# Causal attention in a three-part transformer block: value products half a step later, the first head load earlier, and the causal mask of the maxima added by VectorE

## The edit

Four things. (1) The mask of the diagonal chunk is no longer added in PSUM by two products of an identity with a mask: VectorE's `tensor_tensor_reduce` reads the chunk and a mask tile in SBUF (`past`), adds them and takes the maximum in one instruction, writing the masked scores to a scratch tile. (2) The products of a duo with the values, in two halves of the query columns, come half a duo later: half 0 after the second score unit of the next duo, half 1 after the first one of the duo behind that; `d_probs` has six slots in place of four, and the copy and the transposes of the sums move along. (3) The stacks `q` and `k` live from the projection on, and the first pair is loaded from within it, in two halves of the tokens: the first once half of the tiles are stored, the second once all are. Both loads are issued in SyncE's queue behind its last step. (4) GpSimd fills `k` with ones during the projection, where VectorE and GpSimd had filled a half each in front of the attention.

```diff
@@ project_heads, SyncE; GpSimd has a memset of m.k in front of its steps
             stepped(sp, load, -1, NT)
+            sp.wait_ge(stacks_set, 1)
+            for half in range(2):
+                for slot in range(2):
+                    sp.wait_ge(parts_out[slot], 16 * (NT // 4) * (half + 1))
+                load_heads(nc, m, 0, 0, slice(half * S // 2, (half + 1) * S // 2))
             for slot in range(2):
                 sp.wait_ge(mid_out[slot], 16 * (NT // 2))
-                sp.wait_ge(parts_out[slot], 16 * (NT // 2))
...
@@ duo_items
-            items[duo + 2].append(("sums", g, False))
+            items[duo + 3].append(("sums", g, False))
...
-FREE_ST, FREE_PROBS, FREE_O = 2, 4, 1
+PROBS = 6
+FREE_ST, FREE_PROBS, FREE_O = 2, PROBS, 1
+def load_heads(nc, m, p, b, columns):
+    for i in range(2):
+        for stack, first, parts in ((m.q, 0, Q_PARTS), (m.k, D, K_PARTS)):
+            for n, part in enumerate(parts):
+                nc.sync.dma_start(stack[i * HALF + n * HD:i * HALF + (n + 1) * HD, b, columns].bitcast(F32),
+                                  m.parts_dram[part, bass.ds(first + (2 * p + i) * HD, HD), columns]).then_inc(m.stack_in[b], 16)
...
@@ causal_attention, TensorE: chunk
-                last = c == t // GT
                 for head in range(2):
-                    mm = nc.tensor.matmul(s_ps[:, (n + head) % BANKS, 0:w], q[rows(head, SROWS), b, t * P:(t + 1) * P],
-                                          k[rows(head, SROWS), b, c * GW:c * GW + w], start=True, stop=not last)
-                    if not last:
-                        mm.then_inc(s_made, 1)
-                if last:
-                    for head in range(2):
-                        nc.tensor.matmul(s_ps[:, (n + head) % BANKS, w - P:w], m.identb[:], m.cmask[:, 2],
-                                         start=False, stop=True).then_inc(s_made, 1)
+                    nc.tensor.matmul(s_ps[:, (n + head) % BANKS, 0:w], q[rows(head, SROWS), b, t * P:(t + 1) * P],
+                                     k[rows(head, SROWS), b, c * GW:c * GW + w], start=True, stop=True).then_inc(s_made, 1)
...
@@ TensorE: body
                             scores(p + 1, 1 - b, j)
-                        sum_values(p, b, duo, j)
+                        if j == 1:
+                            sum_values(p, b, duo, 0)
+                        elif duo > 0:
+                            sum_values(p, b, duo - 1, 1)
                     for which in items[2:]:
                         item(p, b, turn, which, more)
+                sum_values(p, b, NDUO - 1, 1)
                 item(p, b, turn, ("sums", NG - 1, False), more)
...
@@ ScalarE
-                    if n % 2 == 0 and n // 2 - 1 in GROUP_END:
+                    if n % 2 == 1 and n // 2 - 1 in GROUP_END:
                         copy_sums(p, GROUP_END[n // 2 - 1])
...
@@ VectorE: item
                     for head in range(2):
-                        dve.wait_ge(s_made, base + n + head + 1)
-                        nc.vector.tensor_reduce(chunk_max[:, g % 2, head, t % GT, c:c + 1], s_ps[:, (n + head) % BANKS, 0:w],
-                                                AX.X, ALU.max).then_inc(s_read, 1)
+                        largest, s = chunk_max[:, g % 2, head, t % GT, c:c + 1], s_ps[:, (n + head) % BANKS, 0:w]
+                        if c == g:
+                            if i > 0 or not (isinstance(p, int) and p < 0):
+                                dve.wait_ge(s_read, base + n + head - 1)
+                            pass_gate(dve, sem, s_made, base + n + head + 1)
+                            nc.vector.tensor_tensor_reduce(out=masked[:, head, 0:w], in0=s, in1=past[:, GW - w:GW], scale=1.0, scalar=-3e38,
+                                                           op0=ALU.add, op1=ALU.max, accum_out=largest).then_inc(s_read, 1)
+                        else:
+                            dve.wait_ge(s_made, base + n + head + 1)
+                            nc.vector.tensor_reduce(largest, s, AX.X, ALU.max).then_inc(s_read, 1)
```

More of the change, by code:

```diff
@@ L754, in project_heads @@
         names = """c_w_in c_xT_made c_xT_copied qk_summed v_summed v_biased qk_biased turned_made crossed_made rot_made
-            rotT_made rotT_high_made rotT_split""".split()
+            rotT_made rotT_high_made rotT_split stacks_set""".split()
         (w_in, xT_made, xT_copied, qk_summed, v_summed, v_biased, qk_biased, turned_made, crossed_made, rot_made,
-         rotT_made, rotT_high_made, rotT_split) = (ctx.enter_context(nc.semaphore(n)) for n in names)
+         rotT_made, rotT_high_made, rotT_split, stacks_set) = (ctx.enter_context(nc.semaphore(n)) for n in names)
         base_in = [ctx.enter_context(nc.semaphore(f"c_base_in{i}")) for i in range(2)]
@@ L924, in _ @@
             nc.gpsimd.memset(m.V[:, :, :, HD:HD + 1], 1.0)
+            nc.gpsimd.memset(m.k[:].bitcast(F32), 1.0).then_inc(stacks_set, 1)
             def step(pair, odd):
@@ L1037, in ps @@
             return ctx.enter_context(nc.psum_tensor(name, shape, dt))
-        names = """s_made s_read st_made exp_made pv_done o_read v_cleared v_in neg_made max_high_made split_made maxT_copied
+        names = """past_set s_made s_read st_made exp_made pv_done o_read v_cleared v_in neg_made max_high_made split_made maxT_copied
             max_row_in max_in""".split()
-        (s_made, s_read, st_made, exp_made, pv_done, o_read, v_cleared, v_in, neg_made, max_high_made, split_made, maxT_copied,
+        (past_set, s_made, s_read, st_made, exp_made, pv_done, o_read, v_cleared, v_in, neg_made, max_high_made, split_made, maxT_copied,
          max_row_in, max_in) = (ctx.enter_context(nc.semaphore("d_" + n)) for n in names)
[L1043 to L1048, removed]
+        q, k, stack_in = m.q, m.k, m.stack_in
         vh = sb("d_v", [P, 2, 2, NT, 32])
+        probs = sb("d_probs", [P, PROBS, 2, GW])
         sums = sb("d_sums", [P, 2, GW])
+        past = sb("d_past", [P, GW])
+        masked = sb("d_masked", [P, 2, GW])
         chunk_max = sb("d_chunk_max", [P, 2, 2, GT, NG])
@@ L1077, in _ @@
         def _(sp):
[L1078 to L1085, removed]
             def max_rows(p, b, g):
@@ L1094, in max_rows @@
                 pass_gate(sp, sem, max_in, 32 * (NG * p + g) + 32)
-            sp.wait_ge(ones_set[0], 1)
-            load(0, 0)
             for kind, g, _ in FIRST_ITEMS:
@@ L1104, in body @@
                     sp.wait_ge(exp_made, FREE_ST + NU * p)
-                    sp.wait_ge(ones_set[1], 1)
-                    load(p + 1, 1 - b)
+                    load_heads(nc, m, p + 1, 1 - b, slice(0, S))
                 for kind, g, ahead in PAIR_ITEMS if more else LAST_ITEMS:
@@ L1118, in chunk @@
                 if i == 0:
-                    pe.wait_ge(stack_in[b], 192 * turn + 192)
-                last = c == t // GT
+                    pe.wait_ge(stack_in[b], 16 * 12 * (turn + 1) + (16 * 12 if b == 0 else 0))
                 for head in range(2):
-                    mm = nc.tensor.matmul(s_ps[:, (n + head) % BANKS, 0:w], q[rows(head, SROWS), b, t * P:(t + 1) * P],
-                                          k[rows(head, SROWS), b, c * GW:c * GW + w], start=True, stop=not last)
-                    if not last:
-                        mm.then_inc(s_made, 1)
-                if last:
-                    for head in range(2):
-                        nc.tensor.matmul(s_ps[:, (n + head) % BANKS, w - P:w], m.identb[:], m.cmask[:, 2],
-                                         start=False, stop=True).then_inc(s_made, 1)
+                    nc.tensor.matmul(s_ps[:, (n + head) % BANKS, 0:w], q[rows(head, SROWS), b, t * P:(t + 1) * P],
+                                     k[rows(head, SROWS), b, c * GW:c * GW + w], start=True, stop=True).then_inc(s_made, 1)
             def item(p, b, turn, which, more):
@@ L1182, in sum_values @@
                     cols = slice(max(first_column(n), half * GW // 2), (half + 1) * GW // 2)
-                    mm = nc.tensor.matmul(o_ps[32 * c:32 * c + 32, cols], vh[:, b, head, j0 + odd], probs[:, n % 4, head, cols],
+                    mm = nc.tensor.matmul(o_ps[32 * c:32 * c + 32, cols], vh[:, b, head, j0 + odd], probs[:, n % PROBS, head, cols],
                                           start=(j0 == 0 and half == 0), stop=(j0 == GT * g + 2 * half), skip_group_check=True)
@@ L1222, in exponentials @@
                 act.wait_ge(st_made, NU * p + n + 1)
-                act.wait_ge(pv_done, FREE_PROBS + NU * p + n - 3)
-                nc.scalar.activation(probs[:, n % 4, :, col:GW], st[:, n % 2, :, col:GW], ACT.Exp).then_inc(exp_made, 1)
+                act.wait_ge(pv_done, NU * p + n + 1)
+                nc.scalar.activation(probs[:, n % PROBS, :, col:GW], st[:, n % 2, :, col:GW], ACT.Exp).then_inc(exp_made, 1)
             exponentials(0, 0)
@@ L1273, in item @@
                                             AX.X, ALU.add).then_inc(s_read, 1)
```

(10 more changed lines are left out.)

## The program it belongs to

```
q = rope(proj(wq, bq)); k = rope(proj(wk, bk)); v = proj(wv, bv)   # (1, 16, 4096, 16)
score = jnp.einsum('bhqd,bhkd->bhqk', q, k) / math.sqrt(HEAD_DIM)
causal = jnp.tril(jnp.ones((S, S), dtype=bool))
score = jnp.where(causal[None, None], score, -jnp.inf)
attn = jax.nn.softmax(score, axis=-1)
out = jnp.einsum('bhqk,bhkd->bhqd', attn, v)
...
x = x + 0.5 * _L0_ffn_ref(_layernorm(x, axis=-1), ...)
x = x + _L0_attn_ref(_layernorm(x, axis=-1), ...)
x = x + 0.5 * _L0_ffn_ref(_layernorm(x, axis=-1), ...)
```

## The kernel as it stood

| | before |
|---|---|
| median of 3 runs | 5197.53 us (5187.23 to 5225.91) |
| profiled execution, and its span | 5145.98 us, 5144.2 us |
| busy share of the span: TensorE, VectorE, ScalarE, GpSimd | 87%, 74%, 52%, 24% |
| causal attention, first chunk product to last, about | 1703 to 3555 us |
| 2300 to 2500 us: busy TensorE, VectorE, ScalarE | 186.95, 162.72, 129.85 us of 200 |
| granted TensorE clock, 200 us windows from 1900 to 3500 us | 0.89 to 0.97 of full speed |
| the same, 5 us windows from 2225 to 2265 us | 0.50 |

### One profiled run, no edit

How to read it: one execution, slowest core, us unless ns; L and a number is a source line. 1 busy time by engine, 2 the same in 40 slices (tenths; PEclk the granted TensorE clock), 3 DMA queues, 4 the chain that set the end, 5 groups by cost and what they waited for, 6 DMA issues and landing times. The chain is left out here.

```text
span 5144.2 us, 100298 instructions
## 1 busy us (share of the span) xinstructions
PE 4460.5 (87%) x32768; PEld 2876.3 (56%) x32768; DVE 3797.7 (74%) x8761; ACT 2693.9 (52%) x5074; POOL 1235.2 (24%) x1285
## 2 busy tenths in 40 slices
PE   5888898987987499999999999998688889788887
PEld 4777676776764133333333333333477768677776
DVE  6888557887558587878877788874688856688855
ACT  5666335665323066656655566656366643466632
POOL 4544104554015000000000000001545420444500
PEclk9999999999999599989988899989899999899999
DMA  2001100001016402020210202001100110000012
GB/s 74 18 18 32 34 16 22 17 18 40 26 50 172 50 2 27 2 27 2 27 27 2 27 2 27 2 1 31 56 16 18 36 30 16 22 18 17 31 37 75
DMA packets 178153, 149.61 MB, mean 29 GB/s; under 512 B 22128, under 2 KB 173264, under 8 KB 176336
## 3 DMA queue, kind: packets, MB, share of 16 engines
q1 hardware_dynamic: 135760, 120.78, 10.2%
q10 hardware_dynamic: 42112, 25.17, 1.6%
HBM read 82.45 MB, written 29.88 MB: 22 GB/s over the span
## 5 line engine op out<-in xcount | busy, mean ns | idle before, releaser
L1254 DVE TENSOR_REDUCE d_chunk_max<-d_s 128x1 f32<-128x512 f32 (+3 forms) x2304 | 1378.0, 642 | 339.1 <-PE d_s L1122 233.4
L1224 ACT ACTIVATE d_probs<-d_st 128x1024 f32<-128x1024 f32 (+3 forms) x1152 | 1094.1, 956 | 699.9 <-PE d_st L1159 385.0
L315 ACT ACTIVATE probs_s<-scores_s,nbias_s,rnorm_s 128x256 f32<-128x256 f32 x1024 | 601.0, 588 | 420.3 <-DVE nbias_s L357 420.0
L1183 PE MATMUL d_o<-d_probs,d_v 128*32 128x256 f32 (+1 forms) x8704 | 736.2, 405 | 49.5 <-ACT d_probs L1224 47.7
L1122 PE MATMUL d_s<-d_k,d_q 48*128 48x512 f32 (+3 forms) x2304 | 596.2, 514 | 126.8 <-DVE d_chunk_max L1254 72.1
L1122 PEld LDWEIGHTS d_s<-d_k,d_q 48*128 48x128 f32 x2304 | 230.2, 196 | 628.2 <-DVE d_chunk_max L1254 535.5
L351 DVE CUSTOM_DVE_ANT_0 scores_s<-ring_s,masks 128x256 f32<-128x256 f32 x1024 | 371.6, 417 | 260.4 <-PE ring_s L247 260.4
L1159 PE MATMUL d_st<-d_q,d_k 50*128 50x512 f32 (+3 forms) x2304 | 489.9, 421 | 0.3 <-ACT d_probs L1224 0.3
L233 PE MATMUL ring_s<-ident,probs_s 128*128 128x128 f32 x2048 | 262.0, 279 | 196.1 <-DVE tokens L393 184.4
L1297 POOL CAST d_max_parts<-d_neg_max 128x8 fp32r<-128x8 f32 x64 | 12.2, 191 | 1730.0 <-DVE d_neg_max L1260 1670.6
L1183 PEld LDWEIGHTS d_o<-d_probs,d_v 128*32 128x32 f32 x8704 | 175.4, 110 | 383.2 <-issue 207.6
(11 more groups left out here) (143 smaller groups left out, 8419.1 us busy)
## 6 DMA issues: line engine op xcount, KB each, us to landing
rope_raw_s<-in_rope_dram SPq DMA_DIRECT2D x128, 128.0 KB, 3.4
parts_dram<-c_partsT ACTq DMA_DIRECT2D x32, 512.0 KB, 3.4
d_q<-parts_dram SPq DMA_DIRECT2D x48, 256.0 KB, 11.1
d_k<-parts_dram SPq DMA_DIRECT2D x48, 256.0 KB, 15.4
h_s<-tokens SPq DMA_DIRECT2D x128, 64.0 KB
mlp_h_s<-tokens SPq DMA_DIRECT2D x32, 256.0 KB
h_s<-tokens SPq DMA_DIRECT2D x128, 63.5 KB
mlp_h_s<-tokens SPq DMA_DIRECT2D x32, 254.0 KB
```

Source lines behind the costliest of these rows:

```text
L315: nc.scalar.activation(probs[:, cur.slot, head], scores[:, head], ACT.Exp, bias=nbias[:, cur.slot, head:head + 1], scale=rnorm[:, cur.slot ...
L1183: mm = nc.tensor.matmul(o_ps[32 * c:32 * c + 32, cols], vh[:, b, head, j0 + odd], probs[:, n % 4, head, cols], start=(j0 == 0 and half == ...
L1224: nc.scalar.activation(probs[:, n % 4, :, col:GW], st[:, n % 2, :, col:GW], ACT.Exp).then_inc(exp_made, 1)
L1254: nc.vector.tensor_reduce(chunk_max[:, g % 2, head, t % GT, c:c + 1], s_ps[:, (n + head) % BANKS, 0:w], AX.X, ALU.max).then_inc(s_read, 1)
```

## Expected

TensorE was taken to bound the attention until VectorE takes over; 80 + 25 + 12, about 115 us, off 5197 gave 5082 us. Predicted 5085 us, 8 times in 10 between 5020 and 5155; faster by over 1% 0.83.

## Timing with the edit

The edit saved 3.0% of the run time.

| | before | after |
|---|---|---|
| median | 5192.38 us (5184.83 to 5225.91, 4 executions) | 5037.95 us (5012.69 to 5060.51, 4 executions) |
| ratio, 95% interval | | 0.9696 (0.9635 to 0.9757) |
| profiled execution, mean granted clock | 5145.98 us, 0.940 | 5051.81 us, 0.940 |

3.0% faster, some 155 us. The two profiled executions differ by only 94 us: they happened to run at the same mean granted clock, while twelve other executions of the kernel before had 0.922 to 0.938.

What follows compares the result with a forecast made beforehand.

Steps and rivals of the forecast that it cites:

- mask products that leave TensorE: Diagonal chunks of the attention: about 0.32 us saved on TensorE for each of 256 chunks, some 80 us.
- value products that no longer wait for exponentials: Later value halves in the attention: remove TensorE waits of 47.7 us in all, of which 25 us counted as gain.
- the first load: Before the first attention chunk, where TensorE stood 39.5 us: 15 us saved, less a few for filling k; 12 in the sum.
- TensorE sets the pace of the attention: Causal attention, 2300 to 2500 us: TensorE busy 187 of 200 us, VectorE 163, ScalarE 130; work leaving TensorE's queue shortens it.
- come back as waits for PSUM banks: Off-diagonal chunks: VectorE has no slack, so part of the 47.7 us turns into PSUM bank waits; only 25 us counted.
- the clock only as a danger: Slower case: VectorE limits, 100 us more at half clock eat 50 us, slower diagonal maxima the rest: 5230 us; slower by over 1%: 0.04.
- VectorE would pay almost nothing: Diagonal maxima on VectorE: add and maximum in one instruction over 256 columns takes 421 ns, the plain maximum 420 ns.
- a gate: A gate in front of each of 512 VectorE diagonal maxima: perhaps 20 to 30 us, on an engine waiting most there.

## Afterwards

### Why the prediction was right, and where its terms were not

The forecast was 5085 us, 115 us faster, from 80 us for mask products that leave TensorE, 25 us for value products that no longer wait for exponentials, and 12 us for the first load. Measured were 5037.95 us, ratio 0.9696 (0.9635 to 0.9757), some 155 us. The reading that TensorE sets the pace of the attention was right, and the time lay in the range; two of the three terms were mis-sized, and one effect was missing. "At equal clock" means here: the distance from a line through executions of the kernel before, which fall by 4.6 us for each 0.001 of TensorE's mean granted clock.

**Main cause: the later value halves, by the stall that they take away and by the clock that this keeps up.** With them undone and everything else of the change kept, the kernel took 5130.4 us, ratio 0.9888; with only the early load undone 5023.66 us, ratio 0.9692. These two lie 107 us apart, so taken out the late halves cost two thirds of the gain, where the forecast gave them 25 of 115 us; put in alone they gave a ratio of 0.9843, about half of it. At equal clock the mask is the larger part (60 to 68 us, against 32 to 43). The late halves act twice:

- *The stall itself, 32 to 43 us.* At each change to the next 512 queries ScalarE copied the sums of the old group ahead of the exponential that the next value product wanted, and TensorE stood about 0.9 us, 56 times, 47.7 us in all. Done alone, the late halves gave 43 us at equal clock; taken out of the changed kernel they cost 32. The forecast halved this term because it expected the waits to come back as waits for PSUM banks; with the late halves alone they did not (73.1 us, 72.1 before). The stalls came once per group and not in every chunk.
- *The clock, some 25 to 75 us.* Kernels with the late halves ran at a mean granted clock of 0.941 (22 executions of five kernels), those without at 0.930 (22 of three). By the line that makes 26 us between the kernel before and the late halves alone, 44 us between it and the changed kernel, and 74 us between the two kernels that differ by 107 us. The trace shows a part of how: with the late halves undone 11 of 16 falls to 1.2 GHz in the attention lie at the 0.9 us stall, each with 3 to 10 us at half clock in the middle of a pair, 99 us in all, which by the line is an estimate of 44 of the 74 us; with the late halves no fall lies at such a stall, and nearly all lie within 19 us behind the end of a pair. The forecast used the clock only as a danger, at 0.50 after each change of pair; in the trace of before it fell at five of seven changes, and twice at the stall. The Trainium skill ("TensorE: Matmul & The Clock Gate", "A second HAM failure mode: psum-queue depth-cycling") tells of a kernel whose clock oscillates because TensorE idles briefly and often between groups of matmuls; the traces here agree as far as idle times of 0.75 to 0.97 us go, but only some of them have a fall.

**The mask, 60 to 68 us and not 80.** Alone it gave 68 us at equal clock; with its products put back on TensorE, and VectorE's mask kept, the changed kernel lost 60. The price of the products was right: with no mask in the maxima at all the kernel was 78 us faster at equal clock than with the late halves alone. The step that failed is that VectorE would pay almost nothing. The add and maximum itself does cost what the plain maximum costs (423 and 420 ns over 256 columns), but with no mask in the maxima the changed kernel was 19 us faster at equal clock, so VectorE's side takes a quarter of the gain back. It does so in the wide diagonal chunks. A step of 256 columns became 0.40 us shorter, as short as without any mask (1.14 and 1.13 us), one of 512 columns only 0.20 us (1.44 us; 1.28 without a mask): VectorE's first add starts 0.69 us behind its chunk, a plain maximum 0.53 us. With 64 chunks of each width the differences of 0.01, 0.07 and 0.16 us (256, 384 and 512 columns) make an estimate of 15 us. The forecast named 20 to 30 us for a gate, and counted them as hidden in VectorE's waits. TensorE's waits for PSUM banks are no measure of this: they grew from 72.1 to 93.0 us, but stand at 87.4 with no mask at all (1690 to 3430 us):

```profile
PE d_s L1123 <- DVE d_chunk_max L1254: 87.4, 166, 2.9
```

**The first load, 11 us in the traces and none in the times.** Forecast were 12 us. TensorE's wait fell from 39.5 to 27.7 us, and from the beginning of the projection to the first chunk it took 190.4 us in place of 201.4 (201.8 with the load undone). Yet with the load undone the kernel was as fast at equal clock (-102 us both, with ranges of 19 and 11 us). Some of that may lie in the comparison: TensorE's clock stands at 0.50 in this wait, so 11 us less of it raise the mean clock by some 0.001, worth 5 us by the line (an estimate). On the way some 7 us more were lost, where the first half of the load ran beside the last stores of the projection: in the changed kernel's trace ScalarE's last two copies there waited 7.05 and 5.58 us for a store to leave their buffer, before 2.72 and 2.76 us. The copies in the timeline:

```profile
1670.05 0.58 ACT L868 CAST c_partsT<-c_rotT_ps 128x512 fp32r<-128x512 f32 x1 [7.05 <-DMA parts_dram<-c_partsT]
...
1676.22 0.59 ACT L868 CAST c_partsT<-c_rotT_ps 128x512 fp32r<-128x512 f32 x1 [5.58 <-DMA parts_dram<-c_partsT]
```

At equal clock the whole change gave 102 us, against 115 forecast. The parts put in alone add up to 111 (68 for the mask, 43 for the late halves), taken out one at a time to 92 (60 and 32), so they disturb each other a little. The some 50 us beyond the 102 are for the most part the clock, by the line 44. The near agreement of 115 with 102 owes something to errors that cancel: 12 to 20 us too many for the mask, 7 to 18 too few for the late halves. The clock carried the time some 47 us below the forecast, still within its range of 5020 to 5155 us.

Not settled: why the clock falls at some of the 0.9 us stalls and not at others, and differs from execution to execution (0.922 to 0.940 for the kernel before), and how long it stays down at the change of pair, where stretches of 3 to 99 us at half clock stand in the traces.

### What to carry to other kernels

A short stall that returns regularly on TensorE may cost more than its length, as the clock can fall at it: look at the granted clock around the stall before its price is taken from the wait alone. Where a side task of the feeding engine (here a copy of finished sums) comes ahead of what TensorE waits for, let TensorE consume one step later, and give the buffer the slots for that. When executions of one kernel scatter, compare them at equal granted clock: here that turned differences of 20 us, hidden in a scatter of 80, into readable ones. An idle time that stands at half clock anyway, as the wait for the first load did, is underpriced that way.

### What the runs showed of the hardware that had not been expected

- At two changes of pair TensorE stood up to 8.37 us in the changed kernel with no releaser in the profile, while the next heads' stacks were being loaded: between 2200 and 2205 us TensorE was busy for 0.20 us with the DMA engines full. In all such waits made 25.9 us against 7.3 before, and 15.2 with the early load undone; the cause was not looked for.

```profile
2200.00:2205.00 5.00, 0.20 (x2) 0.00 (x0) 1.29 (x2) 0.00 (x0) 0.00 (x0) 0.50 1.15 144
```
